# Local attention: values stationary on two column halves, transposed weights moving, reciprocals spread over partitions by TensorE

### What does this kernel compute?

```
q = _apply_rope(q, sin, cos)
k = _apply_rope(k, sin, cos)
logits = jnp.einsum('bhqd,bhkd->bhqk', q, k) / math.sqrt(DH)
mask = (j > i) | (i - j > WINDOW)
logits = jnp.where(mask, -jnp.inf, logits)
lse = jax.nn.logsumexp(logits, axis=-1, keepdims=True)
denom_log = jnp.logaddexp(lse, attn_sink.reshape(1, H, 1, 1))
attn = jnp.exp(logits - denom_log)
y = jnp.einsum('bhqk,bhkd->bhqd', attn, v)
y = y.transpose(0, 2, 1, 3).reshape(Bx, Tx, H * DH)
x = x + (y @ proj_w + proj_b)
```

### What was edited?

The value product is turned round: a head's 64 value columns become the stationary operand, on one half of the columns of TensorE's array for each of the two heads, and the transposed weights of 128 queries move. The sums then come out transposed (head and width on partitions, queries along the free axis), so the four transposes of a unit's result go. The reciprocal of a denominator, formerly one per partition, now varies along the free axis: a unit's 128x8 reciprocals are transposed by TensorE into 8x128, copied by ScalarE to SBUF (RT), spread over 128 partitions by four matmuls with a 0/1 selector of 8 rows, copied by ScalarE to SBUF (RB), and multiplied by VectorE with the sums. The reciprocals are taken two steps earlier, and they use the bank of the latest rotary product in PSUM. The semaphore counts of the constants rise by one, for the selector; `d_yt` and `d_yc` count two stages for each unit.

```diff
         "c_experts": np.arange(32).astype(np.float32),
         "c_zero_rows": np.zeros((SLOTS1, P), np.float32),
+        "c_spread": (np.arange(8)[:, None, None] == 2 * np.arange(4)[None, :, None]
+                     + np.arange(P)[None, None] // dh).astype(np.float32),
     }
 
...
         sc_flat = SC[:].rearrange("p s k -> p (s k)")
         TS = sc_flat[:, 0:1024].rearrange("p (s k) -> p s k", s=2)
-        YS = sc_flat[:, 1024:2048].rearrange("p (s k) -> p s k", s=2)
+        RB, RT = sc_flat[:, 1024:1536], sc_flat[0:2 * TPB, 1536:1536 + P]
+        select = XNS[0:2 * TPB, TPB:2 * TPB, 0:P]
         PT = PTC[:].rearrange("p c k -> p (c k)")[:, 0:1024].rearrange("p (s k) -> p s k", s=2)
         YTC = VBD[:].rearrange("p b c k -> p (b c k)")[:, 0:1024].rearrange("p (s k) -> p s k", s=2)
...
             return bank[4] if r == 1 else bank[r % 2]
 
+        def recip_bank(m):
+
+            last = min(sum(at <= TPB * m + 6 for at in ROPE_AT) + 2, 3 * NG - 1)
+            if last == 3 * NG - 1:
+                last -= 1
+            return rope_bank(last), last
+
         def wait_rope_sum(eng, r):
             if r < NDVE:
...
                              (v_bias[:], t["L1_ffn_qkv_b"][QD + KD:].partition_broadcast(P)),
                              (proj_b[:], t["L1_ffn_proj_b"].partition_broadcast(P)),
-                             (sink[:], t["L1_ffn_attn_sink"].partition_broadcast(P))):
+                             (sink[:], t["L1_ffn_attn_sink"].partition_broadcast(P)),
+                             (select, t["c_spread"])):
                 sp.dma_start(dst, src).then_inc(d_cl, 16)
 
...
 
             norm_roots(0)
-            pool.wait_ge(d_cl, 16 * 9)
+            pool.wait_ge(d_cl, 16 * 10)
             pool.wait_ge(d_vw, 1)
             pool.tensor_tensor(WL[:, GW:GW + KD], w_raw[:, GW:GW + KD], WH[:, GW:GW + KD].bitcast(F32),
...
                     mm.then_inc(d_vp, 1)
 
-            def rope_products(r, outT):
+            def rope_products(r, spread_out):
 
                 kind, n = rope_block(r)
...
                 if r >= 2 and r != 3:
                     pe.wait_ge(d_t, 2 * r - 3)
-                if outT and r % 2 == 0:
-                    pe.wait_ge(d_yc, outT)
+                if spread_out:
+                    pe.wait_ge(d_yc, 2 * spread_out)
                 w0 = 2 * P if kind == "k" else n % 2 * P
                 wc, o = slice(w0, w0 + P), rope_bank(r)[:, :]
...
                 if i == 0 and n:
                     pe.wait_ge(d_ys, n)
-                for hd in range(2):
-                    o = bank[6][:, i * P + hd * DH:i * P + (hd + 1) * DH]
-                    for kb in range(2):
+                for kb in range(2):
+                    for hd in range(2):
                         if i or kb:
-                            mm = pe.matmul(o, PT[:, q % 2, (2 * hd + kb) * P:(2 * hd + kb + 1) * P],
+                            mm = pe.matmul(bank[6][hd * DH:(hd + 1) * DH, i * P:(i + 1) * P],
                                            VS[:, b * TPB + i - 1 + kb, g * DH:(g + 1) * DH],
-                                           start=(kb == 0 or i == 0), stop=(kb == 1))
+                                           PT[:, q % 2, (2 * hd + kb) * P:(2 * hd + kb + 1) * P],
+                                           start=(kb == 0 or i == 0), stop=(kb == 1), skip_group_check=True)
                 mm.then_inc(d_y, 1)
 
...
                 mm.then_inc(e_rk, 1)
 
-            def out_transposed(m, ropes):
-                pe.wait_ge(d_ys, m + 1)
-                pe.wait_ge(d_t, 2 * ((ropes - 1) // 2 * 2) + 1)
+            def recip_transposed(m):
+                dst, last = recip_bank(m)
+                pe.wait_ge(d_rc, m + 1)
+                pe.wait_ge(d_t, 2 * last + 1)
                 if m:
-                    pe.wait_ge(d_yc, m)
+                    pe.wait_ge(d_yc, 2 * m)
+                pe.transpose(dst[0:2 * TPB, 0:P], den[:, m % 2].rearrange("p i h -> p (i h)"), ident[:]).then_inc(d_yt, 1)
+
+            def recip_spread(m):
+                pe.wait_ge(d_yc, 2 * m + 1)
                 for i in range(TPB):
-                    mm = pe.transpose(bank[0][:, i * P:(i + 1) * P], YS[:, m % 2, i * P:(i + 1) * P], ident[:])
+                    mm = pe.matmul(recip_bank(m)[0][:, i * P:(i + 1) * P], select[:, i, :], RT, start=True, stop=True)
                 mm.then_inc(d_yt, 1)
 
             def project_d(m):
                 b, c = m // PAIRS, m % PAIRS
-                pe.wait_ge(d_yc, m + 1)
+                pe.wait_ge(d_ys, m + 1)
                 if m == 0:
                     pe.wait_ge(d_v, 4)
...
                     values(q - 2)
                 if q in ROPE_AT:
-                    rope_products(ropes, max(0, (q - 6) // 4))
+                    rope_products(ropes, max(0, (q - 4) // 4))
                     ropes += 1
+                m, k = (q - 6) // 4, (q - 6) % 4
+                if 0 <= m < NU and k == 0:
+                    recip_transposed(m)
                 if T_LAG <= q < NQ + T_LAG:
                     probs_transposed_d(q - T_LAG)
+                if 0 <= m < NU and k == 1:
+                    recip_spread(m)
                 if T_LAG < q <= NQ + T_LAG:
                     attend_d(q - T_LAG - 1)
                 if q == NQ - 8:
                     pe.wait_ge(d_t, 2 * 3 * NG - 1)
+                    pe.wait_ge(d_yc, 2 * NU - 8)
                     transpose_tokens(s_xr, 1, XR, (bank[1], None), [0])
                 if q == NQ - 6:
...
                     ranks(0)
                 m, k = (q - 5) // 4 - 1, (q - 5) % 4
-                if 0 <= m < NU and k == 0:
-                    out_transposed(m, ropes)
                 if 0 <= m < NU and k == 2:
                     project_d(m)
...
                     out_c(u // TPB - 1)
                 if u == NT - 2:
-                    act.wait_ge(d_cl, 16 * 9)
+                    act.wait_ge(d_cl, 16 * 10)
                     act.copy(WH[:, GW:GW + KD], w_raw[:, GW:GW + KD]).then_inc(d_vw, 1)
                     high_group(0)
...
 
             for q in range(NQ + 2 * TPB):
+                m, k = (q - 6) // 4, (q - 6) % 4
+                if k == 0 and 0 <= m < NU:
+                    act.wait_ge(d_yt, 2 * m + 1)
+                    act.copy(RT, recip_bank(m)[0][0:2 * TPB, 0:P]).then_inc(d_yc, 1)
                 if T_LAG <= q < NQ + T_LAG:
                     y = q - T_LAG
...
                              bank[4 + y % 2][:, :].rearrange("p (h k j) -> p h k j", h=2, k=2)[:, :, h, :])\
                        .then_inc(d_pt, 1)
+                if k == 1 and 0 <= m < NU:
+                    act.wait_ge(d_yt, 2 * m + 2)
+                    if m:
+                        act.wait_ge(d_ys, m)
+                    act.copy(RB, recip_bank(m)[0][:, :]).then_inc(d_yc, 1)
                 if q < NQ:
                     n, i = q // TPB, q % TPB
...
                     act.wait_ge(d_zs, m + 1)
                     act.activation(den[:, m % 2], zs[:, m % 2], ACT.Exp).then_inc(d_es, 1)
-                m, k = (q - 6) // 4 - 1, (q - 6) % 4
-                if k == 0 and 0 <= m < NU:
-                    act.wait_ge(d_yt, m + 1)
-                    if m >= 2:
-                        act.wait_ge(d_pr, m - 1)
-                    act.copy(YTC[:, m % 2], bank[0][:, :]).then_inc(d_yc, 1)
                 if q - 1 in ROPE_AT:
                     high_qk(highs)
...
                     dve.tensor_tensor(TS[:, r % 2], T1[:, r % 2], T2[:, r % 2], ALU.add).then_inc(d_ts0, 1)
 
-            dve.wait_ge(d_cl, 16 * 9)
+            dve.wait_ge(d_cl, 16 * 10)
             for r in range(2):
                 rope_terms(r)
...
                         .then_inc(d_zs, 1)
                 m, k = q // 4 - 1, q % 4
-                if k == 3 and 0 <= m < NU:
+                if k == 1 and 0 <= m < NU:
                     dve.wait_ge(d_es, m + 1)
                     dve.wait_ge(d_e, TPB * (m + 1))
...
                     dve.wait_ge(d_dn, m + 1)
                     dve.reciprocal(den[:, m % 2], den[:, m % 2]).then_inc(d_rc, 1)
-                    dve.wait_ge(d_rc, m + 1)
+                if k == 3 and 0 <= m < NU:
+                    dve.wait_ge(d_yc, 2 * m + 2)
                     dve.wait_ge(d_y, TPB * (m + 1))
                     if m >= 2:
-                        dve.wait_ge(d_yt, m - 1)
-                    dve.tensor_tensor(YS[:, m % 2].rearrange("p (x d) -> p x d", d=DH),
-                                      bank[6][:, :].rearrange("p (x d) -> p x d", d=DH),
-                                      spread(den[:, m % 2].rearrange("p i h -> p (i h)"), 2, DH), ALU.mult)\
-                        .then_inc(d_ys, 1)
+                        dve.wait_ge(d_pr, m - 1)
+                    dve.tensor_tensor(YTC[:, m % 2], bank[6][:, :], RB, ALU.mult).then_inc(d_ys, 1)
                 if q == TPB * (PAIRS + 2):
                     dve.wait_ge(d_x0, NB)
```

(6 more changed lines are left out.)

### Where does the old version spend its time?

The page is one execution under the profiler, slowest core; times in us unless marked ns, Lnnn a source line. Parts: engine busy times, 40 slices in busy tenths (PEclk is TensorE's granted clock), DMA queues, the critical chain, the costliest instruction groups (busy, mean ns, idle before and its releaser), DMA issues.

```text
span 534.8 us, 8459 instructions
## 1 busy us (share of the span) xinstructions
PE 350.2 (65%) x2683; PEld 304.6 (57%) x2683; DVE 289.0 (54%) x959; ACT 213.1 (40%) x592; POOL 207.2 (39%) x216
## 2 busy tenths in 40 slices
PE   3640977289897378888998888866206980399300
PEld 3530976159886368878887888866203660166200
DVE  3650111568786995878888788582602330043522
ACT  1220543044352145676776776762003440044100
POOL 3028476520003645435354464106674003700173
PEclk9955899589999786999999999998556996599755
DMA  5803464720400231223512221402691184112411
GB/s 128 329 30 92 150 211 146 275 79 1 118 17 0 64 85 40 56 70 117 149 43 56 63 72 40 129 2 71 244 201 34 40 185 113 51 29 61 103 50 45
DMA packets 44100, 50.64 MB, mean 95 GB/s; under 512 B 7108, under 2 KB 36159, under 8 KB 43977
## 3 DMA queue, kind: packets, MB, share of 16 engines
q1 hardware_dynamic: 39636, 40.29, 27.3%
q0 software_dynamic: 3888, 9.59, 5.5%
q10 hardware_dynamic: 533, 0.22, 0.2%
HBM read 33.81 MB, written 13.55 MB: 89 GB/s over the span
## 4 chain that ended last, share of the span: by engine, by line
PE 42%; DVE 23%; issue 15%; DMA 8%; POOL 6%; ACT 5%; SPq 0%; POOLq 0%; ACTq 0%; DVEq 0%
PE mid L1270 6%; PE top L1146 5%; DVE BIG L1787 4%; DVE BIG L1920 3%; PE top L1290 3%; PE bank L1036 3%; DVE BIG L1783 2%; PE bank L1246 2%; PE mid L1119 2%; PE mid L1120 2%; DMA BIG<-in_L_ffn_packed_dram,ids 2%; PE top L1187 2%; PE mid L960 2%; DVE nm L1925 2%; PE top L1279 2%
## 5 line engine op out<-in xcount | busy, mean ns | idle before, releaser
L1469 ACT ACTIVATE BIG<-BIG,nm 128x256 f32<-128x256 f32 (+1 forms) x128 | 60.7, 476 | 23.4 <-DVE nm L1925 23.4
L1146 PE MATMUL top<-BIG,PTC 128*128 128x64 f32 x448 | 60.7, 278 | 12.0 <-DVE BIG L1960 8.6
L1146 PEld LDWEIGHTS top<-BIG,PTC 128*128 128x128 f32 x448 | 58.0, 201 | 14.1 <-ACT PTC L1459 8.5
L1920 DVE CUSTOM_DVE_ANT_0 BIG<-mid,own_head 128x256 f32<-128x256 f32 (+1 forms) x128 | 44.6, 385 | 24.7 <-PE mid L1120 24.3
L1986 DVE TENSOR_TENSOR PTC<-mid,PTC 128x256 f32<-128x256 f32 x32 | 13.6, 424 | 65.4 <-ACT PTC L1510 65.4
L834 POOL DMA_INDIRECT xs_dram<-XR,slot x32 | 31.7, 989 | 33.6 <-issue 30.0
L799 POOL TENSOR_TENSOR BIG<-BIG 128x512 f32<-128x512 f32 x21 | 26.7, 1273 | 34.6 <-DVE BIG L1787 30.4
L1270 PE MATMUL mid<-BIG,VBD 128*64 (+1 forms) x256 | 34.6, 417 | 4.4 <-ACT VBD L1504 4.4
L1120 PE MATMUL mid<-HL,HH 128*128 128x256 f32 (+1 forms) x128 | 35.0, 294 | 0.0
L804 POOL TENSOR_TENSOR W2H<-BIG,HH 128x512 fp32r<-128x512 f32 x16 | 20.4, 1278 | 32.0 <-ACT HH L1423 32.0
L1365 ACT ACTIVATE BIG<-mid,BIG 128x128 f32<-128x128 f32 x60 | 17.1, 368 | 38.2 <-PE mid L960 38.2
(11 more groups left out here) (316 smaller groups left out, 983.8 us busy)
## 6 DMA issues: line engine op xcount, KB each, us to landing
BIG<-in_L_ffn_packed_dram SPq DMA_DIRECT2D x8, 578.0 KB, 10.0
ys_dram<-W SPq DMA_DIRECT2D x32, 128.0 KB, 2.4
BIG<-in_L_ffn_packed_dram SPq DMA_DIRECT2D x2, 1536.0 KB, 8.8
VTH<-HH SPq DMA_DIRECT2D x16, 128.0 KB, 2.3
VTH<-W2H SPq DMA_DIRECT2D x16, 128.0 KB, 2.3
VTL<-HH SPq DMA_DIRECT2D x16, 128.0 KB, 2.3
VTL<-W2H SPq DMA_DIRECT2D x16, 128.0 KB, 2.4
BIG<-in_L_ffn_packed_dram SPq DMA_DIRECT2D x5, 384.0 KB, 3.4
```

The source lines that it names most:

```text
L1146: mm = pe.matmul(o, PT[:, q % 2, (2 * hd + kb) * P:(2 * hd + kb + 1) * P], VS[:, b * TPB + i - 1 + kb, g * DH:(g + 1) * DH], start=(kb == ...
L1469: ins = act.activation(pr, pr, ACT.Exp, bias=nm[:, n % 2, i, hd:hd + 1], scale=DH ** -0.5, accum_out=lD[:, n % 2, i, hd:hd + 1])
L1920: ins = dve.tensor_tensor_reduce(SM[:, q % 4, at], bank[2 + q % 2][:, at], window[:, k0:256], 1.0, -3e38, ALU.add, ALU.max, mD[:, q % 4, h ...
```

### How long did it take before?

| what | value |
|---|---|
| median of 3 runs | 541.74 us (538.17 to 542.16) |
| the profiled execution's own time | 536.55 us |
| its span in the trace | 534.8 us |
| TensorE matmul busy | 350.2 us (65%) |
| TensorE weight load busy | 304.6 us (57%) |
| VectorE busy | 289.0 us (54%) |
| ScalarE busy | 213.1 us (40%) |
| chain that ended last | TensorE 42%, VectorE 23%, issue 15%, DMA 8% |
| value products of the attention (L1146) | 448 records, 60.7 us busy |
| the scaling by reciprocals (L1960) | 16 records |
| transposes of the scaled sums (L1176) | 64 records, 10.4 us busy |
| projection (L1187) | 128 records, 18.1 us busy |

### What did the forecast say?

TensorE was taken as the bound until VectorE and waits take over: 25 us off the value product, 11 us added by spreading, about 14 us less work, about 10 us arriving. Predicted 532 us, range 518 to 548 us.

### Did it help?

Run time went up by 3.7%.

The kernel after takes 559.62 us (median of 4 runs, 557.56 to 564.12) against 540.43 us (median of 4, 538.17 to 542.16): a ratio of 1.0369 with a 95% interval of 1.029 to 1.0448. It is slower by 19 us.

A forecast was written before the change was run, and what follows sets the result against it.

The forecast's parts named there:

- TensorE as the bound, with every price at the full clock: Where the change acts, TensorE is busiest, 16.93 of 20 us at full clock, VectorE close behind at 16.20.
- The value product cheaper by 25 us: Value product on TensorE: 448 records, each 0.057 us cheaper (0.125 to 0.068 us), take away about 25 us.
- The spreading of the reciprocals dearer by 11 us: Per unit, eight added records (1.11 us) and a short transpose, less four transposes (0.62): 0.7 us more, 11 over 16 units.
- TensorE's work less by 14 us: TensorE's work in total: about 25 us off the value product, 11 us added by the spreading, so about 14 us less.
- About a microsecond of stall in most units, much of it in place of waits that go: TensorE at the reciprocals' transpose, behind the scores: VectorE releases source and bank only after rotary terms, stalling about a microsecond.
- About 10 us at the end: Whole kernel: VectorE's own work stays, so of TensorE's 14 us less work about 10 us arrive as gain.
- The strongest way to the other side: TensorE stands 2 us per unit on reciprocals and ScalarE copies, 32 us, ending near 555 us; slower by over 1%: 0.25.

### Why was the prediction wrong?

**The outcome.** Forecast were 532 us and faster; measured were 559.62 against 540.43 us, slower by 3.7%. The main cause is TensorE's clock. In seven of the 16 units TensorE stands (waits with nothing to do) for 2 us or more on the reciprocal of the softmax denominators, and behind each such stand the trace shows the granted clock at 0.50 to 0.69, so 1.2 GHz for most of the next 3 us; behind four of them it was still 0.50 in the 3.6 us after that. With unused transposes put into the stands, the wait itself left in place, the clock was 1.00 from 210 to 370 us and the kernel took 540.85 us.

**TensorE as the bound, with every price at the full clock: this is the step that failed.** Every price was taken from stretches at clock 1.00, and the forecast had no term for the clock. Behind the long stands four transposes took 1.06 us instead of 0.62, and eight records of the value product 1.12 instead of 0.66. Over the attention the lower clock takes away 28 us of TensorE's time in the kernel after and 8 us in the kernel before, an estimate from windows of 20 us as 20 us x (1 - clock); the 21 us between them are about the 19 us lost. That TensorE still set the pace shows in VectorE's waits for scores, which went from 23.3 to 45.3 us.

**The value product cheaper by 25 us: right in direction, too large.** Eight records went from 1.00 to 0.66 us at full clock. Over the 48 steps with eight records that is 48 x 0.34 = 16 us, and the 16 steps with four records add 3 us (0.63 to 0.44 us each). Measured to the start of the work that follows, eight records took 0.84 us before (261.24 to 262.08 us) and 0.58 us after (276.98 to 277.56 us), which makes 12 us over the 48 steps. The forecast took its price from sixteen records in one run, over which the tail of the last record is spread; here it falls on eight.

**The spreading of the reciprocals dearer by 11 us: about right.** Its eight records took 1.15 us at full clock, against 1.11 us forecast; the transpose of the reciprocals is one short record more.

**TensorE's work less by 14 us: too large.** The figures above leave between 1 us (12 - 11) and 8 us (19 - 11). With a constant in place of the reciprocals, which removes the wait and keeps all the work, TensorE was busy for 355.1 us against 350.2 us before, at a mean clock of 0.840 against 0.842.

**About a microsecond of stall in most units, much of it in place of waits that go: too short, but the exchange was right.** The stands were 2 us or more in seven even units and about 1 us in six odd ones, 20.5 us in all. All of TensorE's waits in the attention came to 22.4 us, against 24.0 us before, so it did not stand longer; what the forecast missed is what the clock does behind the long ones. In six of the seven the addition of the denominators on VectorE took 1.22 us instead of about 0.16: it ended with a GpSimd operation that ran beside it (in one of them at 280.05 and 280.04 us).

**About 10 us at the end: near what the kernel gains without the wait, but by luck.** With a constant in place of the reciprocals, all work kept, the ratio was 0.9822, 540.43 x 0.0178 = 9.6 us less than before (7.5 us by the medians, 531.28 against 538.77). Yet TensorE then stood 11.2 us in the attention instead of 24.0: the gain came from waits that went and not from 14 us of work. With the wait in place and its stands filled, the change came out about even (ratio 1.0037). Leaving the stands empty then costs (1.0369 - 1.0037) x 540.43 = 18 us. Not all of it is new: the kernel before has one fall of the clock of its own (0.50 for 10 us behind a stand of 2.02 us), and filling spared that one as well.

**The strongest way to the other side, 555 us by 2 us of standing and copies in each of 16 units: near the time, for the wrong reason.** It counted 32 us of lost time. The stands were 20.5 us and took the place of other waits. The same wait put into the kernel before, where TensorE stands 10.9 us on it, left the time at 537.45 us, a ratio of 0.9958.

The Trainium skill, "TensorE: Matmul & The Clock Gate", section "What's actually happening", says that the clock has two levels and that how busy the engine has been recently decides between them. The trace agrees: the lower level stood behind each of the stands of 2 us on the reciprocal.

### What carries over to other kernels?

Where the busiest engine is TensorE, price a new wait by what its clock does behind it, not only by its length: here filling the stands with unused work gave back 19 us (559.62 to 540.85 us), and doing without the wait 10 us more (531.28 us). The stands of about 1 us on the same wait were followed by the full clock. A cheaper operation can make the same wait longer, since the engine may come to it earlier: with the old value product TensorE stood 10.9 us on this wait, with the new one 20.5 us, though no run took that apart from the other differences. So look at what releases the wait and move that forward. Here sum and reciprocal, 0.37 us of VectorE, put ahead of 2.2 us of rotary terms, turned 3.7% slower into 1.7% faster (531.56 us; 1.3% by the medians).

### What did the runs show of the hardware?

A clock that falls can be held with unused work: transposes that nobody reads, in time that was lost anyway, took the kernel from 559.62 to 540.85 us.

The length of a stand alone does not tell whether the clock falls. All seven stands of 2.03 to 2.68 us on the reciprocal were followed by a lower clock, and the six of 0.74 to 0.99 us by 1.00. In the kernel before with the wait added, two of three stands of 1.53 or 1.54 us were followed by a lower clock, and one of 2.93 us on another wait by 1.00. In the kernel with a constant in place of the reciprocals, one of 1.07 us (at 212.47 us) was followed by 0.51 over the next 3 us. No run here shows what else decides.

A VectorE operation on 128x8 elements, the addition of the denominators, took 166 ns in the median of 16 and up to 1,226 ns beside a GpSimd operation. The Trainium skill, "SBUF — State Buffer", section "SBUF: two separate sides", says that a VectorE operation with two inputs in SBUF and a GpSimd operation that reads SBUF exclude each other for the whole of an instruction. The trace agrees, 280.05 and 280.04 us for their ends. In the kernel before, the last of the rotary terms took up to 1,821 ns (752 in the median), and the addition of the denominators 168 ns at most; which operation was held up changed with the order. No run here took the GpSimd operation away, so this part was read, not tested.
